# Weights of a mixture of experts cast to bf16 on the way into SBUF instead of through a copy in DRAM

**Profile.** The page is one execution under the profiler, slowest core; times in us unless marked ns, Lnnn a source line. Parts: engine busy times, 40 slices in busy tenths (PEclk is TensorE's granted clock), DMA queues, the critical chain, the costliest instruction groups (busy, mean ns, idle before and its releaser), DMA issues.

```text
span 2630.2 us, 26329 instructions; the slowest of 8 cores (2594.9 to 2630.2 us)
## 1 busy us (share of the span) xinstructions
PE 2144.7 (82%) x9600; PEld 932.2 (35%) x9600; DVE 729.2 (28%) x945; ACT 706.2 (27%) x1256; POOL 49.3 (2%) x175
## 2 busy tenths in 40 slices
PE   1437999789899898575793466799999999999999
PEld 0113344334333333132241122344444444444444
DVE  3422432342524333241333111212030220302213
ACT  4204422432633334152433322111202112021120
POOL 0000000000000000000000000000000000000000
PEclk9678999899999999787896788899999999999999
DMA  7462429638476675549313200000010000100003
GB/s 152 101 96 62 91 44 119 124 88 113 106 107 113 113 116 99 89 114 125 80 53 105 80 16 24 0 1 32 33 64 33 32 33 33 64 33 32 1 32 128
DMA packets 207551, 189.56 MB, mean 72 GB/s; under 512 B 176448, under 2 KB 176576, under 8 KB 205248
## 3 DMA queue, kind: packets, MB, share of 16 engines
q1 hardware_dynamic: 194624, 141.73, 20.4%
q0 software_dynamic: 12800, 46.16, 14.8%
HBM read 182.63 MB, written 48.23 MB: 88 GB/s over the span
## 4 chain that ended last, share of the span: by engine, by line
PE 66%; DMA 11%; ACT 8%; DVE 5%; SPq 3%; issue 2%; ACTq 2%; DVEq 2%
PE pO L915 17%; PE sp L894 17%; PE pO L553 8%; PE pO L522 7%; DMA xb<-xkv 7%; PE pO L434 4%; SPq L231 3%; PE sp L825 3%; PE sp L830 3%; DMA xb<-xq 3%; ACTq L51 2%; PE sp L365 2%; PE pO L268 2%; PE pO L864 2%; DVEq L51 2%
## 5 line engine op out<-in xcount | busy, mean ns | idle before, releaser
L894 PE MATMUL sp<-Q_sb,w 128*128 128x512 bf16 x2048 | 443.3, 379 | 0.0
L915 PE MATMUL pO<-w_sb,hb 128*128 128x512 bf16 x2048 | 443.3, 379 | 0.0
L924 DVE SCALAR_TENSOR_TENSOR O<-pO,c_sb,O 128x1024 f32<-128x1024 f32 x128 | 164.3, 1284 | 719.7 <-PE pO L915 719.7
L902 ACT ACTIVATE hb<-sp 128x1024 bf16<-128x1024 f32 x128 | 130.9, 1023 | 753.1 <-PE sp L894 753.1
L434 PE MATMUL pO<-V_sb,PTd 128*128 128x512 bf16 x1088 | 265.9, 401 | 78.0 <-DMA PTd<-P 74.8
L365 PE MATMUL sp<-K_sb,Q_sb 128*128 128x512 bf16 x1088 | 257.2, 392 | 50.6 <-ACT P L407 39.3
L553 PE MATMUL pO<-wkv_sb,xlnT 128*128 128x512 bf16 x1024 | 236.0, 384 | 63.6 <-DVE V_sb L566 63.6
L915 PEld LDWEIGHTS pO<-w_sb,hb 128*128 128x128 bf16 x2048 | 200.4, 98 | 241.7
L894 PEld LDWEIGHTS sp<-Q_sb,w 128*128 128x128 bf16 x2048 | 200.4, 98 | 241.7
L522 PE MATMUL pO<-xlnT,wkv_sb 128*128 128x512 bf16 x1024 | 226.5, 384 | 57.3 <-DMA xlnT<-xlnb 57.3
L825 PE MATMUL sp<-Q_sb,wgu 128*128 128x512 bf16 x256 | 111.0, 433 | 103.3 <-DVE hb L844 80.1
(11 more groups left out here) (77 smaller groups left out, 1027.1 us busy)
## 6 DMA issues: line engine op xcount, KB each, us to landing
xb<-xkv SPq DMA_DIRECT2D x64, 512.0 KB, 4.5
xb<-xq SPq DMA_DIRECT2D x32, 512.0 KB, 4.7
w1s<-w1p POOLq DMA_DIRECT2D x8, 2048.0 KB, 42.0
w2s<-w2p POOLq DMA_DIRECT2D x8, 2048.0 KB, 42.8
w<-w1s SPq DMA_DIRECT2D x8, 2048.0 KB, 8.1
w_sb<-w2s SPq DMA_DIRECT2D x8, 2048.0 KB, 8.0
out<-O SPq DMA_DIRECT2D x16, 512.0 KB, 2.6
wkv_sb<-wkvh POOLq DMA_DIRECT2D x2, 2048.0 KB, 30.7
```

The costliest lines, as they stand in the source:

```text
L894: p.emit("tensor", lambda e, e_i=e_i, th=th, fc=fc, dc=dc, nbq=nbq, jj=jj: e.matmul(sp[jj][:, nbq * 512:nbq * 512 + 512], w1_sb[e_i % 2][: ...
L902: p.emit("scalar", lambda e, th=th, fc=fc, jj=jj: e.activation(out=hb[th][:, fc * 1024: fc * 1024 + 1024], in_=sp[jj][:], func=AF.Silu), i ...
L915: p.emit("tensor", lambda e, th=th, tc=tc, fc=fc, nbq=nbq: e.matmul(pO[tc % 2][:, nbq * 512:nbq * 512 + 512], hb[th][:, fc * 1024 + tc * 1 ...
L924: p.emit("vector", lambda e, tl=tl, tc=tc, e_i=e_i: e.scalar_tensor_tensor(out=O[tl][:], in0=pO[tc % 2][:], scalar=c_sb[:, tl * 8 + e_i: t ...
```

**Starting point.**

| what | value |
| --- | --- |
| time, median of 3 runs | 2632.9 us (2627.61 to 2638.86) |
| profiled execution, its own time | 2632.17 us |
| its span, slowest core (4) | 2630.2 us |
| spans of cores 0 to 7 | 2594.9, 2617.2, 2602.4, 2621.2, 2630.2, 2621.6, 2605.2, 2617.9 us |
| granted TensorE clock, by core | 0.922 to 0.931 |
| TensorE busy | 2144.7 us (82%) |
| idle of TensorE for V_sb (DVE), 150 to 1430 us, cores 0 to 7 | 41.3, 47.0, 47.0, 50.6, 63.6, 58.3, 52.6, 57.4 us |
| issues of the casts of w1 and w2 | first at 401.8, last at 1180.8 us; slowest landing 78.2 us |
| first load of wgu, issue | 1430.1 us |
| matmuls of the shared gate/up, first and last start | 1469.2 and 1686.1 us |
| matmuls of the experts' w1 (L894) and w2 (L915) | 443.3 us busy each, for 8 experts |
| DMA moved | 189.56 MB; HBM read 182.63 MB, written 48.23 MB |

**Task.**

```python
# x: (2, 8192, 1024) f32; one layer: causal attention, then a mixture of experts
x = x + attn(layernorm(x), W, b)          # one head of width 1024, causal softmax
xf = layernorm(x).reshape(-1, 1024)
probs = softmax(xf @ router_w)            # 8 experts
topw, topi = top_k(probs, 2);  combine = scatter(topi, topw)     # n x 8
h  = silu(einsum('nd,edf->nef', xf, w1))  # every expert on every token
ye = einsum('nef,efd->ned', h, w2)
routed = einsum('ne,ned->nd', combine, ye)
gate, up = split(xf @ shared_gate_up)
shared = sigmoid(xf @ shared_gate_w) * ((silu(gate) * up) @ shared_down)
x = x + routed + shared
```

**Change tried.** The four bf16 copies in DRAM, the 18 casting transfers that fill them, and the wait for these go. The loads of the shared expert's and the experts' weights move from SyncE's queue to GpSimd's, read the f32 inputs and cast on the way into SBUF. The loads of dw, w2[0] and w1[1], which were all issued ahead of the shared expert, are issued in its steps 0, 2 and 4. Buffers and their number are the same.

```diff
-    if stage == "full":
-        wgus = dram("wgus", [128, 8 * 2048], BF16, kind="ExternalOutput")
-        dws = dram("dws", [128, 8192], BF16, kind="ExternalOutput")
-        w1s = dram("w1s", [8, 128, 8192], BF16, kind="ExternalOutput")
-        w2s = dram("w2s", [8, 128, 8192], BF16, kind="ExternalOutput")
...
-    cast_q = []
-    if stage == "full":
-        cast_q.append(lambda: p.emit("gpsimd", lambda e: e.dma_start(
-            out=wgus, in_=wguh, max_dma_last_dim=8192), inc=CST, inc_n=16))
...
-        for e8 in range(8):
-            cast_q.append(lambda e8=e8: p.emit("gpsimd", lambda e, e8=e8: e.dma_start(
-                out=w1s[e8], in_=w1p[e8], max_dma_last_dim=8192), inc=CST, inc_n=16))
...
-        if cast_q:
-            p.wait("gpsimd", T, T.n)
-            for _ in range(3):
-                if cast_q:
-                    cast_q.pop(0)()
...
-    p.wait("sync", T, t_attn)
-    p.wait("sync", SC, sc_attn)
+    p.wait("gpsimd", T, t_attn)
+    p.wait("gpsimd", SC, sc_attn)
...
-    p.wait("sync", CST, cst_all)
...
-        p.emit("sync", lambda e, fn=fn, li=li: e.dma_start(
-            out=wgu_sb[li][:, 0:1024], in_=wgus[:, fn * 2048:fn * 2048 + 1024]),
-            inc=GU[li], inc_n=16)
+        p.emit("gpsimd", lambda e, fn=fn, li=li: e.dma_start(
+            out=wgu_sb[li][:, 0:1024], in_=wguh[:, fn * 2048:fn * 2048 + 1024],
+            max_dma_last_dim=8192), inc=GU[li], inc_n=16)
...
-    for e0 in range(2):
-        p.emit("sync", lambda e, e0=e0: e.dma_start(
-            out=w1_sb[e0][:], in_=w1s[e0]), inc=W1S[e0], inc_n=16)
-        w1_ld[e0] = W1S[e0].n
...
+    p.emit("gpsimd", lambda e: e.dma_start(
+        out=w1_sb[0][:], in_=w1p[0], max_dma_last_dim=8192), inc=W1S[0], inc_n=16)
+    w1_ld[0] = W1S[0].n
...
         if fc + 2 < 8:
             fn = fc + 2
-            p.wait("sync", T, t_wgu_free[fn % 2])
+            p.wait("gpsimd", T, t_wgu_free[fn % 2])
             load_wgu(fn)
+        if fc == 0:
+            p.emit("gpsimd", lambda e: e.dma_start(out=dw_sb[:], in_=dwh, max_dma_last_dim=8192), inc=DW, inc_n=16)
+            dw_ld = DW.n
+        elif fc == 2:
+            p.emit("gpsimd", lambda e: e.dma_start(
+                out=w2_sb[:], in_=w2p[0], max_dma_last_dim=8192), inc=W2S, inc_n=16)
+            w2_ld[0] = W2S.n
+        elif fc == 4:
+            p.emit("gpsimd", lambda e: e.dma_start(
+                out=w1_sb[1][:], in_=w1p[1], max_dma_last_dim=8192), inc=W1S[1], inc_n=16)
+            w1_ld[1] = W1S[1].n
...
         if e_i + 2 < 8:
-            p.wait("sync", T, t_h_free[par])
-            p.emit("sync", lambda e, e_i=e_i, par=par: e.dma_start(
-                out=w1_sb[par][:], in_=w1s[e_i + 2]), inc=W1S[par], inc_n=16)
+            p.wait("gpsimd", T, t_h_free[par])
+            p.emit("gpsimd", lambda e, e_i=e_i, par=par: e.dma_start(
+                out=w1_sb[par][:], in_=w1p[e_i + 2], max_dma_last_dim=8192), inc=W1S[par], inc_n=16)
...
         if e_i + 1 < 8:
-            p.wait("sync", T, t_ye_last)
-            p.emit("sync", lambda e, e_i=e_i: e.dma_start(
-                out=w2_sb[:], in_=w2s[e_i + 1]), inc=W2S, inc_n=16)
+            p.wait("gpsimd", T, t_ye_last)
+            p.emit("gpsimd", lambda e, e_i=e_i: e.dma_start(
+                out=w2_sb[:], in_=w2p[e_i + 1], max_dma_last_dim=8192), inc=W2S, inc_n=16)
```

More of the change, by code:

```diff
@@ L116, in build_program @@
     GU = [mk("GU0"), mk("GU1")]; GUB = [mk("GU0b"), mk("GU1b")]
-    W1S = [mk("W10"), mk("W11")]; W2S = mk("W2S"); CST = mk("CST")
+    W1S = [mk("W10"), mk("W11")]; W2S = mk("W2S")
     TRDs = [mk(f"TRD{i}") for i in range(3)]
@@ L333, in build_program @@
     lw_wv = WV.n
-    cast_q = []
-    if stage == "full":
-        cast_q.append(lambda: p.emit("gpsimd", lambda e: e.dma_start(
-            out=wgus, in_=wguh, max_dma_last_dim=8192), inc=CST, inc_n=16))
-        cast_q.append(lambda: p.emit("gpsimd", lambda e: e.dma_start(
-            out=dws, in_=dwh, max_dma_last_dim=8192), inc=CST, inc_n=16))
-        for e8 in range(8):
-            cast_q.append(lambda e8=e8: p.emit("gpsimd", lambda e, e8=e8: e.dma_start(
-                out=w1s[e8], in_=w1p[e8], max_dma_last_dim=8192), inc=CST, inc_n=16))
-            cast_q.append(lambda e8=e8: p.emit("gpsimd", lambda e, e8=e8: e.dma_start(
-                out=w2s[e8], in_=w2p[e8], max_dma_last_dim=8192), inc=CST, inc_n=16))
-        cst_all = 16 * len(cast_q)
     p.wait("sync", T, t_phaseq)
@@ L775, in build_program @@
     w2_sb = sbm("w2_sb", [128, 8192], BF16)
-    p.wait("sync", T, t_attn)
-    p.wait("sync", SC, sc_attn)
+    p.wait("gpsimd", T, t_attn)
+    p.wait("gpsimd", SC, sc_attn)
     for _s in range(3):
-        p.wait("sync", TRDs[_s], trd_all_xfT[_s])
-    p.wait("sync", PTR[0], ptr_last[0])
-    p.wait("sync", PTR[1], ptr_last[1])
-    p.wait("sync", CST, cst_all)
+        p.wait("gpsimd", TRDs[_s], trd_all_xfT[_s])
+    p.wait("gpsimd", PTR[0], ptr_last[0])
+    p.wait("gpsimd", PTR[1], ptr_last[1])
     gu_ld = {}
@@ L787, in load_wgu @@
         li = fn % 2
-        p.emit("sync", lambda e, fn=fn, li=li: e.dma_start(
-            out=wgu_sb[li][:, 0:1024], in_=wgus[:, fn * 2048:fn * 2048 + 1024]),
-            inc=GU[li], inc_n=16)
-        p.emit("sync", lambda e, fn=fn, li=li: e.dma_start(
-            out=wgu_sb[li][:, 1024:2048], in_=wgus[:, fn * 2048 + 1024:fn * 2048 + 2048]),
-            inc=GUB[li], inc_n=16)
+        p.emit("gpsimd", lambda e, fn=fn, li=li: e.dma_start(
+            out=wgu_sb[li][:, 0:1024], in_=wguh[:, fn * 2048:fn * 2048 + 1024],
+            max_dma_last_dim=8192), inc=GU[li], inc_n=16)
+        p.emit("gpsimd", lambda e, fn=fn, li=li: e.dma_start(
+            out=wgu_sb[li][:, 1024:2048], in_=wguh[:, fn * 2048 + 1024:fn * 2048 + 2048],
+            max_dma_last_dim=8192), inc=GUB[li], inc_n=16)
         gu_ld[fn] = (GU[li].n, GUB[li].n)
@@ L797, in build_program @@
         load_wgu(f0)
-    p.emit("sync", lambda e: e.dma_start(out=dw_sb[:], in_=dws), inc=DW, inc_n=16)
-    dw_ld = DW.n
     w1_ld = {}
     w2_ld = {}
-    for e0 in range(2):
-        p.emit("sync", lambda e, e0=e0: e.dma_start(
-            out=w1_sb[e0][:], in_=w1s[e0]), inc=W1S[e0], inc_n=16)
-        w1_ld[e0] = W1S[e0].n
-    p.emit("sync", lambda e: e.dma_start(
-        out=w2_sb[:], in_=w2s[0]), inc=W2S, inc_n=16)
-    w2_ld[0] = W2S.n
+    p.emit("gpsimd", lambda e: e.dma_start(
+        out=w1_sb[0][:], in_=w1p[0], max_dma_last_dim=8192), inc=W1S[0], inc_n=16)
+    w1_ld[0] = W1S[0].n
     t_wgu_free = [0, 0]
```

**After the run.** Run time went down by 2.8%.

The changed kernel takes 2557.57 us (median of 10 runs) against 2630.81 us before (median of 10): the ratio is 0.9716, with a 95% interval of 0.9703 to 0.9728, so it is 2.8% faster. One of the executions before and two of those after lie 8% and more above their median, with the cores of one die at a lower clock; such executions count in the medians given in this document and are left out of its ratios.

The account below looks back on a forecast made before the run. The prediction took TensorE to be the attention stage's limit except where idle, with two V_sb stalls behind casts. The slowest core gains 79 us, the kernel's end about 75: 2632.9 - 75 = 2558 us, range 2535 to 2596.

Parts of the forecast that it names:

- the two V_sb stalls: Attention stage: TensorE idles 31.30 and 32.32 us for VectorE's V_sb copies, late behind xkv loads; both go, 64 us.
- Taking the gain from the slowest core after: Whole kernel: core 3, at 2621.2 us with 50.6 us waited, is slowest without the stalls, so the end falls about 75.
- the 79 us of the slowest core: Attention on the slowest core: 64 us of V_sb stalls, 11 behind the first batch, about 4 from matmuls after stalls.
- the 15 us of small terms: Attention stage: 11 us for the wait behind the first batch and about 4 us for matmuls after the two stalls.
- The wait behind the first batch, 11 us: Attention, behind the first batch of casts: 11 us of a 12.52 us wait goes.
- the cold matmuls, 4 us: Attention: the first 16 matmuls after the two stalls, 5.17 and 6.01 us against 3.6 warm, give back about 4 us.
- Counting nothing for the loads behind the router: Behind the router: casting loads on GpSimd's queue fit in 39, 27 and 55 us of room, so they add nothing.
- The way to slower, w2 loads of 78 us: Expert stage: w2 loads near 78 us would miss their 55 us by 23, seven times, giving near 2720 us.

**Why the prediction was right.**

The forecast was 2558 us; 2557.57 was measured. The mechanism was right: bf16 copies cast through DRAM during attention held up that stage's own transfers, and without them that time comes back. That the two times agree to half a microsecond is luck, as the terms below show.

**What bounds the kernel, and the two V_sb stalls.** The prediction blamed two idle stretches of TensorE, 31 and 32 us, on VectorE: it stood in program order before loads of xkv (the rows of the next keys) that casts in flight held up for 45 and 23 us, and so copied V_sb late, for which TensorE waits. That is the main cause, and it was shown. With only the casts at the ends of blocks 5 and 6 put back into the changed kernel, a third of the bytes, it took 2628.33 us, 0.9960 of the kernel before, where the changed kernel is at 0.9716: 64 of the 75 us. Both stalls came back on all cores, 41 to 69 us together. With only the casts of blocks 2 to 4 put back, half of the bytes, it took 2559.08 us, 0.9722. The order is different: the loads left 7 to 9 us ahead of the casts of blocks 2 to 4, and 16 and 38 us behind those of blocks 5 and 6. With these last casts held until the loads had landed, no core had a V_sb stall. Not tried was the reverse, the casts of blocks 2 to 4 issued ahead of the loads; those blocks also hold more query tiles, which may cover a late load.

One reading was incomplete. The second stall was put down to a load of 23 us; ahead of it a transpose for Q_sb, which casts had also held up, kept SyncE's queue for 20.8 us, where 1.23 us is the median. Both go with the casts, so the sum did not change by it.

**Taking the gain from the slowest core after.** The sum did not use the 79 us of the slowest core but asked which core would be slowest without its stalls, and so came to 75. The step was right in kind: in the kernel before, with all casts back and with the casts of blocks 5 and 6 alone the slowest core was each time the one with the longest V_sb wait (63.6, 70.0, 69.1 us), and such a core gains more than the kernel does. Core 4 fell by 90.6 us, the profiled spans of the slowest cores by 70.6 (2630.2 to 2559.6), and the ratio gives 0.0284 of 2631, 75 us. Core by core the sum does not hold so well. Core 3, forecast as the slowest after, ended at 2548.2 us; the slowest was core 5 at 2559.6, down by 62 us where its own stall of 58.3 and the 15 us of small terms make 73. Errors of 7 us too slow and 11 us too fast fell on different cores, and the end came out right.

**The wait behind the first batch, 11 us, and the cold matmuls, 4 us.** The prediction took 11 us for a wait of TensorE for a transpose behind the first batch, and 4 us for matmuls that run slower after a stall. With only the first batch of casts put back into the changed kernel it took 2573.36 us, ratio 0.9743 (0.9714 to 0.9773): by the ratios 7 us more than without, in an interval from 0 to 15, by the times 16 us. The stall is in the trace of all cores (9.3 to 15.3 us); its size in the time is open. The slower matmuls were not measured apart. They are visible: 16 matmuls of the V projection took 5.17 and 6.01 us behind the stalls and 3.6 elsewhere. In windows of core 4 before, TensorE's granted clock was half of full speed in the last 8.4 us of the first stall and full again 6 us after it:

```profile
1090.00:1098.40 8.40, 0.00 (x1) 0.03 (x2) 7.19 (x14) 6.62 (x15) 0.00 (x0) 0.50 0.04 17
...
1104.00:1110.00 6.00, 6.00 (x28) 2.48 (x28) 2.45 (x2) 0.00 (x0) 0.00 (x0) 1.00 0.00 0
```

The Trainium skill (TensorE: Matmul & The Clock Gate, Part 1) gives 1.2 and 2.4 GHz as the two levels. The trace agrees with its 0.50 and 1.00.

**Counting nothing for the loads behind the router.** They were taken at 21.8 to 42.0 us per 2 MB of bf16, bounds from other stages, and the room at 55 us for an expert's half and 27 us for a step of the shared expert. At 42.0 us a step of 27 would not have covered one, so zero rested on the lower bound there. They measured 12.8 to 16.7 us in the median, 21.2 at most, and no expert waited. With all casts put back and the new loads kept, the kernel took 2636.44 us, 1.0008 (0.9995 to 1.0021) of the kernel before: this half of the change costs nothing that can be told from zero. An estimate by the Trainium skill (DMA: Bandwidth & Descriptors, Anatomy of one DMA), a fixed 2 us and the bytes at 436 GB/s, gives 11.6 us for the 4.19 MB of f32 that such a load reads. The 12.8 us of one die are near it; the 14.4 to 16.7 us of the other are not.

**The way to slower, w2 loads of 78 us.** It did not come: in the median of each core the w2 loads landed after 12.7 to 16.7 us. The 78 us were the landing of a cast queued behind 6 MB of others in the first batch; the w2 loads go out one at a time.

**Where I misjudged, afterwards.** I expected that putting all casts back, but issuing the last two batches only when the three loads have landed, would leave some 24 us of collision. The kernel took 2602.12 us, ratio 0.9887: some 45 us above the changed kernel, with 16 and 21 us of it on core 4 before the first products with V, where I had taken 12 for each as behind the first batch. The batch was moved from one set of transfers onto the next. With two of these casts at a time in place of three, and the last two a block later, it took 2585.13 us, ratio 0.9794. What stays open is why a 512 KB load takes 45 us beside casts: the DMA engines were 94 to 99% busy, but whether their queues, the memory or the order within them makes the load wait was not tried.

**What to carry to other kernels.**

In this kernel background transfers were paid for by the foreground transfer that fell into their flight, and not by the byte: 18 MB cost nothing that could be measured, 12 MB cost 64 us. Set the issue times of both queues side by side and look for a load or a transpose issued behind a batch, and for the engine that stands before it in order with work behind that others need. When such a stall goes, take the gain from the core that will then be slowest. And before staging a conversion through DRAM, ask if the place of use has room for it: here 2 MB of bf16 landed in 13 to 17 us in the median where 55 us were free.

**What the runs showed of the hardware.**

A load of 512 KB on SyncE's queue took 45 us, ten times its usual 4.5 us, with three casting transfers of 2 MB in flight on GpSimd's. The Trainium skill (DMA: Bandwidth & Descriptors, SWDGE vs HWDGE vs iDMA) says that the transfers of GpSimd and those of SyncE feed different queues in each DMA engine and that the engine goes round-robin between them. An even share by bytes would have about doubled the 4.5 us, an estimate of mine; the trace does not show that. A DMA transpose beside casts held SyncE's queue for 11.37 us in the first batch, for 20.8 us in the sixth and for 15.09 us where casts were issued behind the loads; 1.23 us is the median.

A cast of 2 MB took 12.8 to 16.7 us into SBUF, in stages with little other traffic. From DRAM to DRAM three of them, issued together in the attention stage, kept the DMA engines busy for about 60 us, 20 each (94% busy over 62 us behind batch 5, and 4% in the 8.4 us after).
